# Sums of graph messages: two rounded fp32r products against plain fp32 products on 64-column halves

**Profile.** One profiled execution on the slowest core, in us unless ns is written; L12 is line 12 of the kernel. 1 busy time (PEld: TensorE's weight loads), 2 busy tenths in 40 slices (PEclk: granted clock), 3 DMA queues, 4 the chain that ended last, 5 costly groups with the idle time before them and its releaser, 6 DMA issues. The chain is left out here.

```text
span 1300.4 us, 19267 instructions
## 1 busy us (share of the span) xinstructions
PE 1235.7 (95%) x6012; PEld 981.3 (75%) x6012; DVE 1018.8 (78%) x1799; ACT 852.0 (66%) x772; POOL 668.0 (51%) x482
## 2 busy tenths in 40 slices
PE   6997999999999999999999999988799987999998
PEld 5775777777777777777777777767587776888886
DVE  3426899999999999999999999876776258757444
ACT  2307999999999999999999999848432102312210
POOL 0057778787788778888888888244400000111000
PEclk8998999999999999999999999989899997999999
DMA  9998877877877788776777887796100620000001
GB/s 291 326 327 179 160 150 160 164 150 145 148 157 156 151 161 163 151 146 139 157 155 156 163 153 145 189 356 263 61 1 1 224 66 1 17 2 2 1 26 56
DMA packets 107195, 182.54 MB, mean 140 GB/s; under 512 B 34994, under 2 KB 44512, under 8 KB 106872
## 3 DMA queue, kind: packets, MB, share of 16 engines
q0 software_dynamic: 70704, 105.14, 42.2%
q1 hardware_dynamic: 29336, 64.35, 14.5%
q10 hardware_dynamic: 7088, 12.20, 2.9%
HBM read 140.68 MB, written 40.78 MB: 140 GB/s over the span
## 5 line engine op out<-in xcount | busy, mean ns | idle before, releaser
L230 POOL DMA_INDIRECT w_raw<-q_dram,idx_all x172 | 336.8, 1958 | 61.5 <-issue 48.0
L1082 PE MATMUL ps_x<-wA_hi,hT_hi 128*128 128x512 f32 x668 | 275.0, 412 | 1.3 <-DVE hT_lo L769 1.3
L1082 PE MATMUL ps_x<-wA_hi,hT_lo 128*128 128x512 f32 x668 | 263.8, 395 | 0.0
L1082 PE MATMUL ps_x<-wA_lo,hT_hi 128*128 128x512 f32 x668 | 263.7, 395 | 0.0
L230 POOL DMA_INDIRECT w_raw<-p_dram,idx_all x176 | 180.0, 1023 | 120.3 <-DMA q_dram<-x 61.8
L1082 PEld LDWEIGHTS ps_x<-wA_hi,hT_hi 128*128 128x128 f32 x668 | 125.3, 188 | 46.8 <-issue 16.4
L1082 PEld LDWEIGHTS ps_x<-wA_hi,hT_lo 128*128 128x128 f32 x668 | 125.2, 187 | 30.7
L1082 PEld LDWEIGHTS ps_x<-wA_lo,hT_hi 128*128 128x128 f32 x668 | 125.3, 188 | 26.6
L778 DVE TENSOR_TENSOR x<-ps_x,b 128x512 f32<-128x512 f32 x167 | 113.8, 682 | 26.1 <-PE ps_x L1082 26.1
L1770 POOL TENSOR_TENSOR tmp_n<-X,gam 128x512 f32<-128x512 f32 x10 | 13.9, 1394 | 228.4 <-DVE t_be L1855 183.6
L762 DVE TENSOR_TENSOR h<-ps_x,h 128x1024 f32<-128x1024 f32 x84 | 98.2, 1207 | 4.1 <-ACT h L948 4.1
(11 more groups left out here) (270 smaller groups left out, 2797.2 us busy)
## 6 DMA issues: line engine op xcount, KB each, us to landing
ea_raw<-in_eaT SPq DMA_DIRECT2D x88, 128.0 KB, 4.7
adj_dram<-adj_sb POOLq DMA_DIRECT2D x42, 210.2 KB, 9.6
adj_dram<-agg_sb ACTq DMA_DIRECT2D x11, 640.5 KB, 13.2
U_lo<-adj_dram SPq DMA_DIRECT2D x10, 640.0 KB, 9.5
adjT_dram<-adjT_sb SPq DMA_DIRECT2D x10, 640.0 KB, 9.8
adjT_rest<-adjT_dram SPq DMA_DIRECT2D x7, 640.0 KB, 9.6
w_raw_g<-in_w SPq DMA_DIRECT2D x4, 1024.0 KB, 7.8
agg_dram<-agg_sb POOLq DMA_DIRECT2D x42, 84.0 KB, 3.7
```

The lines of the kernel that those rows point to most:

```text
L230: g.indirect_dma_start(G[:, slot, c * D:(c + 1) * D], None, rows, bass.IndirectOffsetOnAxis(ap=idx_all[:, i:i + 1], axis=0), **op).then_in ...
L1082: last = t.matmul(ps_x2[c % 2][:, :], h[:, b.slot, e], w[:, k, :], start=(k == 0 and i == 0), stop=(k == KD - 1 and i == 2))
```

**Timings so far.**

| what | value |
|---|---|
| time, median of 3 | 1296.75 us (1296.54 to 1297.44) |
| span of the profiled execution | 1300.4 us |
| TensorE matmuls busy | 1235.7 us, 95% |
| TensorE weight loads busy | 981.3 us, 75% |
| VectorE busy | 1018.8 us, 78% |
| ScalarE busy | 852.0 us, 66% |
| GpSimd busy | 668.0 us, 51% |

**Reference program.**

```python
src, dst = edge_index[0], edge_index[1]                  # 21250 edges, sorted by dst
edge_feat = jnp.concatenate([x[src], x[dst], edge_attr], axis=-1)
h = mish(edge_feat @ W1 + b1)
messages = mish(h @ W2 + b2)                             # [21250, 512], fp32
agg = jax.ops.segment_sum(messages, dst, num_segments=x.shape[0])
u = mish(jnp.concatenate([x, agg], axis=-1) @ W3 + b3)
```

**Change tried.** The messages are no longer split into `m_hi` and `m_lo`. The one-hot matrix becomes plain fp32 and 64 columns wide, with an out-of-window key folded into the row numbers. For each tile of edges two plain fp32 matmuls follow one another: the first writes features 0 to 255 to PSUM partitions 0 to 63, the second features 256 to 511 to partitions 64 to 127, so each uses 64 columns of the array. PSUM is copied out as 128 x 256 instead of 128 x 512, and the accumulating DMA writes 64 rows in two halves instead of 42 whole rows. In TensorE's step the sums stand between the second and third product instead of at the end.

```diff
-        m_hi, m_lo = sb("m_hi", [P, TE * D], F32R, ctx), sb("m_lo", [P, TE * D], F32R, ctx)
-        oh_winr = sb("oh_winr", [P, 2, TE, P], F32R, ctx)
+        oh_rows = sb("oh_rows", [P, 2, TE, HC], F32, ctx)
...
-                    g.dma_start(agg_dram[bass.ds(row, W), :], agg_sb[0:W, b.slot, :], accum_op=ALU.add).then_inc(agg_summed, 16)
+                    g.dma_start(agg_dram[bass.ds(row, HC), :].rearrange("w (j d) -> j w d", j=2), agg_sb[:, b.slot, :],
+                                accum_op=ALU.add).then_inc(agg_summed, 16)
...
+                    if c == 0 and b.at(-2).real():
+                        dve_.wait_ge(m2_ready, b.at(-2).count(2))
                     dve_.wait_ge(x2_ready, b.count(TE, c + 1))
                     v.tensor_tensor(x2[:, b.slot, cols(c)], ps_x2[c % 2][:, :], b2[:, :], ALU.add).then_inc(
...
-                    v.tensor_copy(m_hi[:, c], m2[:, b.slot, c]).then_inc(mhi_ready, 1)
...
-                    v.tensor_tensor(m_lo[:, c], m2[:, b.slot, c], m_hi[:, c].bitcast(F32), ALU.subtract).then_inc(mlo_ready, 1)
...
-                    v.tensor_scalar(oh_winr[:, b.slot, e, :], iota_src[:, 0:P], relT[:, e, i], None, ALU.is_equal).then_inc(
+                    v.tensor_scalar(oh_rows[:, b.slot, e, :], iota_src[:, 0:HC], winT[:, e, i], None, ALU.is_equal).then_inc(
                         oh_ready, 1 if e + 1 < b.tiles() else TE - e)
...
-                    v.tensor_copy(agg_sb[:, b.slot, :], ps_agg[:, :]).then_inc(agg_evac, 1)
+                    v.tensor_copy(agg_sb[:, b.slot, :], ps_agg[:, 0:HD]).then_inc(agg_evac, 1)
...
                     if b.at(-2).real():
-                        act.wait_ge(mlo_ready, b.at(-2).count(2))
+                        act.wait_ge(agg_ready, b.at(-2).count(1))
...
                     pe.wait_ge(oh_ready, b.count(TE))
-                    pe.wait_ge(mlo_ready, b.count(2))
+                    pe.wait_ge(m2_ready, b.count(2))
                     if b.at(-1).real():
                         pe.wait_ge(agg_evac, b.at(-1).count(1))
                     for k in range(b.tiles()):
-                        for i, m in enumerate((m_hi, m_lo)):
-                            last = t.matmul(ps_agg[:, :], oh_winr[:, b.slot, k, :], m[:, cols(k)], start=(k == 0 and i == 0),
-                                            stop=(k == b.tiles() - 1 and i == 1))
+                        for j in range(2):
+                            last = t.matmul(ps_agg[j * HC:(j + 1) * HC, 0:HD], oh_rows[:, b.slot, k, :], m2[:, b.slot, k * D + j * HD:k * D + (j + 1) * HD],
+                                            start=(k == 0), stop=(k == b.tiles() - 1))
                     last.then_inc(agg_ready, 1)
...
                 second(s, 0)
                 adjacency(s)
                 second(s, 1)
+                sums(s.at(-2))
                 second(s, 2)
                 second(s, 3)
-                sums(s.at(-2))
```

More of the change, by code:

```diff
@@ L33 @@
 WQ = W * NQ
+HC, HD = P // 2, D // 2
 MAXPASS = -(-N // W)
@@ L37 @@
 assert all(i * PER_W >> 16 == i // W for i in range(N))
-assert WQ <= P <= NC and NP <= NQ * NC
+assert WQ <= P <= NC and NP <= NQ * NC and W <= HC
 EXACT = 4096
@@ L189, in gnn @@
             oh_src = sb("oh_src", [P, 2, TE, NC], F16, edges)
-            agg_sb = sb("agg_sb", [P, 2, D], F32, edges)
+            agg_sb = sb("agg_sb", [P, 2, HD], F32, edges)
             relT = sb("relT", [P, TE, NB], F32, edges)
@@ L207, in gnn @@
             prepare_programs, prepared = prepare(nc, sb, pb, prep_sem, ident, eps_col, half_pi, relT, srcT, qT, idx_all, base_f, base_i, npass, iota_src,
-                    X, w_raw, agg_sb[:, 0, :], h1, wA_hi, wA_lo, w3_hi, w3_lo, wc_hi, wc_lo, b2, b3, x, src, dst, w0a, w0b, w0c, b01, w02, b02, w03, b03,
+                    X, w_raw, agg_sb[:, :, :].rearrange("p u d -> p (u d)"), h1, wA_hi, wA_lo, w3_hi, w3_lo, wc_hi, wc_lo, b2, b3, x, src, dst, w0a, w0b, w0c, b01, w02, b02, w03, b03,
                     p_dram, q_dram, z0_dram, xT_dram, agg_dram, adj_dram, zero_out, zero_agg, p_in, q_in, eaT, ea_raw, ea_in, x2)
@@ L562, in edge_phase @@
         m2 = sb("m2", [P, 2, TE * D], F32, ctx)
-        m_hi, m_lo = sb("m_hi", [P, TE * D], F32R, ctx), sb("m_lo", [P, TE * D], F32R, ctx)
-        inv, keyT = sb("inv", [P, TE, NB], F32, ctx), sb("keyT", [P, TE, NB], F32, ctx)
+        winT, keyT = sb("winT", [P, TE, NB], F32, ctx), sb("keyT", [P, TE, NB], F32, ctx)
         oh_win = sb("oh_win", [P, 2, TE, P], F16, ctx)
-        oh_winr = sb("oh_winr", [P, 2, TE, P], F32R, ctx)
+        oh_rows = sb("oh_rows", [P, 2, TE, HC], F32, ctx)
         load_table = sb("load_table", [1, 1], F32, ctx)
@@ L573, in edge_phase @@
         (x2_evac, dve, pre_ready, sig1, atan1, t1_ready, h1_ready, hi_ready, lo_ready, x2_ready, sig2, atan2, t2_ready,
-         m2_ready, mhi_ready, mlo_ready, oh_ready, adj_ready, adj_evac, agg_ready, agg_evac, ea_hi, ea_ready,
+         m2_ready, oh_ready, adj_ready, adj_evac, agg_ready, agg_evac, ea_hi, ea_ready,
          shifted, turn, pass_free, key_ready, zx_out, zx_ready) = [
@@ L577, in edge_phase @@
                 "x2_evac", "dve", "pre_ready", "sig1", "atan1", "t1_ready", "h1_ready", "hi_ready", "lo_ready", "x2_ready",
-                "sig2", "atan2", "t2_ready", "m2_ready", "mhi_ready", "mlo_ready", "oh_ready", "adj_ready", "adj_evac",
+                "sig2", "atan2", "t2_ready", "m2_ready", "oh_ready", "adj_ready", "adj_evac",
                 "agg_ready", "agg_evac", "ea_hi", "ea_ready", "shifted", "turn",
@@ L728, in keys @@
             v.tensor_copy(base_i[:, :], base_f[:, :]).then_inc(shifted, 1)
-            v.tensor_scalar(inv[:, :, :], relT[:, :, :], float(W), None, ALU.is_ge).then_inc(dve, 1)
+            v.tensor_scalar(winT[:, :, :], relT[:, :, :], float(W), None, ALU.is_ge).then_inc(dve, 1)
             dve_.wait_ge(dve, p * 6 + 3)
-            v.scalar_tensor_tensor(inv[:, :, :], relT[:, :, :], 0.0, inv[:, :, :], ALU.is_lt, ALU.add).then_inc(dve, 1)
+            v.scalar_tensor_tensor(winT[:, :, :], relT[:, :, :], 0.0, winT[:, :, :], ALU.is_lt, ALU.add).then_inc(dve, 1)
             dve_.wait_ge(dve, p * 6 + 4)
-            v.scalar_tensor_tensor(keyT[:, :, :], inv[:, :, :], FAR, relT[:, :, :], ALU.mult, ALU.add).then_inc(dve, 1)
+            v.scalar_tensor_tensor(winT[:, :, :], winT[:, :, :], FAR, relT[:, :, :], ALU.mult, ALU.add).then_inc(dve, 1)
             dve_.wait_ge(dve, p * 6 + 5)
-            v.scalar_tensor_tensor(keyT[:, :, :], qT[:, :, :], float(W), keyT[:, :, :], ALU.mult, ALU.add).then_inc(dve, 1)
+            v.scalar_tensor_tensor(keyT[:, :, :], qT[:, :, :], float(W), winT[:, :, :], ALU.mult, ALU.add).then_inc(dve, 1)
             dve_.wait_ge(dve, p * 6 + 6)
@@ L840, in step @@
                 messages(s.at(-2), 1)
-                message_high(s.at(-2), 0)
-                message_high(s.at(-2), 1)
                 split_edge_attr(s.at(2))
@@ L853, in step @@
                 one_hots(s.at(-1), 3)
-                message_low(s.at(-2), 0)
                 x2_of(s, 1)
@@ L858, in step @@
                 x2_of(s, 2)
-                message_low(s.at(-2), 1)
                 x2_of(s, 3)
@@ L873, in last_messages @@
                         v.tensor_tensor(m2[:, last.slot, c], x2[:, last.slot, c], m2[:, last.slot, c], ALU.mult).then_inc(m2_ready, 1)
[L875 to L878, removed]
                     def node_part(r):
@@ L888, in drain @@
                     messages(b3rd, 1)
-                    message_high(b3rd, 0)
-                    message_high(b3rd, 1)
-                    message_low(b3rd, 0)
                     x2_of(last, 0)
-                    message_low(b3rd, 1)
                     x2_of(last, 1)
@@ L898, in drain @@
                         one_hots(b2nd, e)
-                    message_low(b2nd, 0)
                     x2_of(last, 2)
@@ L902, in drain @@
                         x2_of(last, 3)
-                    message_low(b2nd, 1)
                     for e in range(TE):
@@ L909, in drain @@
                     last_messages(1)
-                    last_low(0)
-                    last_low(1)
                     node_part(1)
@@ L991, in window_sums @@
                     act.sem_inc(turn, 1)
[L992 to L999, removed]
+                    a.copy(agg_sb[:, b.slot, :], ps_agg[:, 0:HD]).then_inc(agg_evac, 1)
                 sigmoid2(b2nd)
@@ L1006, in drain @@
                 window_sums(b3rd)
-                message_high(b2nd, 0, half_of(0))
-                message_high(b2nd, 1, half_of(1))
                 a.activation(load_table[:, :], half_pi[0:1, :], ACT.Sigmoid)
                 act.wait_ge(x2_evac, last.count(TE))
-                act.wait_ge(mlo_ready, b3rd.count(2))
+                act.wait_ge(agg_ready, b3rd.count(1))
                 act.sem_inc(turn, 1)
@@ L1019, in drain @@
                 a.activation(m2[:, last.slot, every], m2[:, last.slot, every], ACT.Sin, scale=-2.0, bias=half_pi[:, :]).then_inc(t2_ready, 1)
```

(2 more changed lines are left out.)

**Forecast.** The prediction took TensorE to bound the blocks, at about 17.4 us each. Switching and an unpaired slot, +17 us over 42 blocks, less 4 us in the drain, gave 1296.75 + 13 = 1310 us, range 1289 to 1375 us.

**Outcome.** The edit cost 2.6% of the run time.

The changed kernel took 1332.44 us (median of 4, 1329.27 to 1333.21), the kernel before 1297.1 us on the same chip (median of 4). The ratio is 1.0256, with a 95% interval of 1.0229 to 1.0283: slower by some 33 us (30 to 37). The two medians alone differ by 35 us, which lies inside that interval. The profiled execution has a span of 1330.3 us, 29.9 us more than that of before.

The account below looks back on a forecast made before the run.

Parts of the forecast that it names:

- TensorE sets the pace of the blocks: Middle of the blocks: TensorE paces at about 17.4 us a block; removing 3.8 us a block from VectorE gives nothing.
- The two 64-column halves run side by side: New sums on TensorE: 16 records overlap in pairs, 1.87 us a block, against 1.87 us for the eight matmuls removed.
- Going into and out of this form and an unpaired slot: TensorE around the sums: some 0.3 us plus perhaps 0.1 us, about +0.4 us a block, 17 us over 42 blocks.
- The drain: End of the blocks: the last block's split no longer stands ahead of its sums, an estimated saving of 4 us.
- 1291 us by a free overlap: TensorE's sums: halves overlap fully, switch costs nothing; drain saving and smoother block starts remain, 1291 us; chance of faster 0.27.
- 1371 us without overlap: TensorE's sums: halves do not overlap, +1.87 us x 42 = 78 us, about 1371 us; chance one in four.

**Why the prediction was wrong.**

The main cause of the measured outcome, 33 us slower, is the accumulating DMA that adds a block's sums into the table in DRAM. As one DMA with three dimensions (two halves, 64 rows, 256 columns) it took 9.4 us to land in the median instead of 3.7, and at the end of the blocks, where each of these DMAs waits for the one before, 24.5 us were lost. With this DMA alone put into the kernel before, the time rose by 1.92% (interval 1.65 to 2.19), about 25 us. With the old DMA put back into the changed kernel, only 0.67% (0.45 to 0.89) was left, about 9 us; split in two plain DMAs for the same 128 pieces, 0.85%, about 11 us.

The prediction was 1310 us, 13 us slower, and went through these steps.

- TensorE sets the pace of the blocks, so taking the split of the messages from VectorE gives nothing there: right. VectorE's busy time fell from 194.5 to 150.6 us in 200 in the middle of the blocks, and the blocks became longer, not shorter (17.54 us each instead of 17.34).
- The two 64-column halves run side by side, so that the new sums cost what the old cost, 1.87 us a block: right, 1.88 us. With the same products made 512 columns wide on one half, they took 3.58 us and the kernel about 72 us more. The Trainium skill says the same in TensorEngine Tiling (Array Packing), Key Properties: different tiles can load weights and multiply in parallel. The trace agrees: the records of the two halves start in pairs, 7 ns apart.
- Going into and out of this form and an unpaired slot cost 0.4 us a block, 17 us in all: a cost of switching is there, but this term was nearly twice what was measured. It was 0.1 us on each side and no unpaired slot, 0.20 us a block in the middle and 9.6 us from the first block's adjacency counts to the last's. The Trainium skill has in TensorEngine Tiling (Array Packing), Key Properties, that a change of the tiling mode drains TensorE, and this trace agrees: steps of 0.33 and 0.34 us instead of 0.233.
- The drain, the last blocks written out at the end, gives back 4 us, as the last split is gone: the direction was right. With the old DMA put back into the changed kernel, the last adjacency counts are 9.5 us late (833.9 against 824.4 us) and the loads of the finished table 6.8 us late (862.08 against 855.24 us), so 2.7 us came back. With the new DMA nothing did: behind the last sums alone 24.5 us were lost.

The step that failed is this last one, by what it left out: the sum had no term for the new DMA. It counted in the drain only the split that goes, though at the end of the blocks the path runs over a chain of these DMAs, each of which waits for the landing of the one before. The row that would have warned was on the page of the kernel before: the DMA of the counts, also of three dimensions and with a short first one (3 groups, 42 rows), landed in 9.6 us beside the 3.7 us of the sums' DMA.

```profile
adj_dram<-adj_sb POOLq DMA_DIRECT2D x42, 210.2 KB, 9.6
agg_dram<-agg_sb POOLq DMA_DIRECT2D x42, 84.0 KB, 3.7
```

The DMA of the counts has more bytes as well (210 KB), so the page alone would not have separated the two causes; with 64 whole rows, 128 KB, written instead, the sums' DMA landed in 4.1 us, and the bytes were ruled out. In the middle of the blocks the slow DMA is hidden in the changed kernel, since a block takes 17.5 us: its last counts start at 833.5 us, and at 833.9 us with the old DMA. At the end nothing hides it. TensorE's granted clock stood at 0.50, the lower of its two levels, from 860 to 890 us, after TensorE had worked for only 1.24 us from 855 to 860 us. What that cost is not separated, but it had only 7 us of work in the stretch, and from the loads of the table on the changed kernel was 2.4 us shorter than before.

The two rivals named in the prediction, 1291 us by a free overlap and 1371 us without overlap, were both about TensorE. The second was well priced: the lost overlap was put at 78 us and measured about 72 us, in a kernel that took 1378 us. The measured time of 1332 us lay in the stated range, which reached that far only for this rival: that was luck, as it lay there for a reason that the prediction did not have. With the old DMA the changed kernel is about 9 us slower (6 to 12) where the prediction had 13 us; that it comes this close owes something to two terms of the sum that were both too large, the switching (17 us for 9.6 us) and the drain (4 us for 2.7 us), with opposite signs.

**What to carry to other kernels.**

A change of where results lie in PSUM also changes the DMA that carries them off. Price that DMA by itself, by landing time and number of packets, and look for it where nothing hides it: at the end of a loop, where each accumulating DMA waits for the last. When an accumulating DMA would need a third dimension, try one plain DMA for each part: here the pair landed in 3.3 us each instead of 9.4 us. Small matmuls on the two column halves of the array did overlap, so half-width fp32 products replaced split products at equal TensorE time, 1.88 us a block, plus 0.2 us for the switch. Here TensorE set the pace, and the 44 us in 200 taken off VectorE gave nothing; where the engine that does the splitting sets the pace it may pay, which no run here shows.

**What the runs showed of the hardware.**

- One accumulating DMA of 128 pieces of 1 KB landed in 9.4 us in the median with three dimensions; as two DMAs of 64 pieces each, in 3.3 us each. One of 64 pieces of 2 KB took 4.1 us. The first brought 912 small packets beside its 128; the count under 512 B in the whole run was 72374 against 35414. Alone on the DMA engines, and with its 8-byte packets over, it still moved its data at 23 GB/s with 0.15 of the 16 engines busy, at most 4 data packets at once where the other forms had 12 to 18. The Trainium skill has in DMA: Bandwidth & Descriptors, Anatomy of one DMA, a fit for DMAs issued by GpSimd of 2.0 us plus the bytes at 436 GB/s. By the Trainium skill's fit 128 KB would be an estimate of 2.3 us and 64 KB one of 2.2 us, which is under all three measurements here, taken beside other traffic; the measurements decide.
- Plain fp32 matmuls on alternate halves of the columns took 1.88 us for 16 records of 256 columns, 0.117 us each; 8 records of 512 columns on one half took 3.58 us, 0.45 us each, which is 0.22 us for 256 columns. The first thus go at 1.9 times the rate, both at the full clock.
- Entering and leaving the form with halved columns added 0.1 us each (steps of 0.33 and 0.34 us instead of 0.233). In the kernel before, the first step between pairs of matmuls on 64-row halves is also 0.34 us, and the next is 0.23 us.
